# Row roots off GpSimd, g scaled after its product, and one wide comparison for the destination one-hots of a piece batch

**Profile.** One profiled execution on the slowest core, in us unless ns is written; L12 is line 12 of the kernel. 1 busy time (PEld: TensorE's weight loads), 2 busy tenths in 40 slices (PEclk: granted clock), 3 DMA queues, 4 the chain that ended last, 5 costly groups with the idle time before them and its releaser, 6 DMA issues. The chain is left out here.

```text
span 1086.0 us, 19965 instructions
## 1 busy us (share of the span) xinstructions
PE 967.2 (89%) x7057; PEld 891.5 (82%) x7057; DVE 646.2 (60%) x1950; ACT 241.8 (22%) x727; POOL 755.9 (70%) x908
## 2 busy tenths in 40 slices
PE   7999799898889989889999988979998888889895
PEld 6888567788889989888988977879988888888884
DVE  3576433855656636646656534667777667666752
ACT  4555400121212212211211211312111111111111
POOL 4533277677777777777777777773777777777772
PEclk9999855698989979988988988989999999999998
DMA  6411233333333333333333333441333333333331
GB/s 204 133 52 56 69 107 104 90 107 107 107 112 108 108 110 109 105 113 107 106 112 109 106 108 111 133 126 48 113 110 115 114 112 113 111 110 106 113 112 53
DMA packets 60810, 115.34 MB, mean 106 GB/s; under 512 B 13414, under 2 KB 37867, under 8 KB 60715
## 3 DMA queue, kind: packets, MB, share of 16 engines
q0 software_dynamic: 34080, 93.11, 29.8%
q1 hardware_dynamic: 26442, 20.70, 6.0%
q10 hardware_dynamic: 192, 0.27, 0.1%
HBM read 101.00 MB, written 13.03 MB: 105 GB/s over the span
## 5 line engine op out<-in xcount | busy, mean ns | idle before, releaser
L636 POOL DMA_INDIRECT msgs<-msg_table,gidx x416 | 400.0, 962 | 142.0 <-issue 123.4
L653 POOL DMA_INDIRECT msgs<-g_table,got_i x294 | 282.3, 960 | 88.1 <-issue 85.1
L1662 PE MATMUL bank<-oh,msgs 128*128 128x80 f32 x1664 | 239.0, 306 | 32.0 <-DMA msgs<-msg_table,gidx 32.0
L1662 PEld LDWEIGHTS bank<-oh,msgs 128*128 128x128 f32 x1664 | 229.2, 221 | 41.4 <-DMA msgs<-msg_table,gidx 31.4
L1799 PE MATMUL bank<-oh,msgs 128*128 128x128 f32 x1176 | 152.7, 280 | 38.0 <-DMA msgs<-g_table,got_i 30.0
L1799 PEld LDWEIGHTS bank<-oh,msgs 128*128 128x128 f32 x1176 | 141.0, 193 | 49.9 <-issue 33.5
L1323 DVE TENSOR_SCALAR shared<-bank,near_dst 128x128 f32<-128x128 f32 x225 | 77.2, 343 | 102.8 <-PE bank L1812 102.4
L1174 DVE TENSOR_TENSOR aggT<-aggT,bank 128x160 f32 x52 | 16.6, 318 | 155.3 <-PE bank L1662 155.3
L1825 PE MATMUL bank<-e_mem,shared 128*128 128x128 f32 x900 | 104.9, 275 | 0.0
L1825 PEld LDWEIGHTS bank<-e_mem,shared 128*128 128x128 f32 x900 | 102.8, 192 | 0.1
L1329 DVE TENSOR_SCALAR oh<-bank,got_s,got_w 128x128 f32<-128x128 f32 x294 | 99.1, 402 | 0.0
(11 more groups left out here) (278 smaller groups left out, 1175.9 us busy)
## 6 DMA issues: line engine op xcount, KB each, us to landing
msgs<-msg_table,gidx POOLq DMA_INDIRECT x416, 2.8
msg_table<-yrow SPq DMA_DIRECT2D x50, 128.0 KB, 1.7
msgs<-g_table,got_i POOLq DMA_INDIRECT x294, 2.8
g_table<-aggT SPq DMA_DIRECT2D x25, 128.0 KB, 2.6
out_dram<-ih_raw SPq DMA_DIRECT2D x12, 256.0 KB, 2.4
xr<-in_x_dram SPq DMA_DIRECT2D x1, 1792.0 KB
shared<-g_table SPq DMA_DIRECT2D x9, 128.0 KB, 2.6
xr<-in_x_dram SPq DMA_DIRECT2D x1, 896.0 KB, 5.4
```

The lines of the kernel that those rows point to most:

```text
L636: pool.indirect_dma_start(msgs[:, b, j, :], None, msg_table, bass.IndirectOffsetOnAxis(ap=gidx[:, t:t + 1], axis=0)).then_inc(s_gathered[b ...
L653: pool.indirect_dma_start(slot_msg[:, 3 * (c % 6) + n, :], None, table, bass.IndirectOffsetOnAxis(ap=got_i[:, t:t + 1], axis=0)).then_inc( ...
L1662: last = pe.matmul(bank[b][:, k * P:k * P + width], msgs[:, b, j, k * P:(k + 1) * P], oh[:, b, j, 0:width], start=(j == 0), stop=(j == GRO ...
```

**Old kernel.**

- median of 3 runs: 1087.24 us (1086.93 to 1087.46)
- profiled execution, its time / its span: 1087.69 us / 1086.0 us
- TensorE matmul busy: 967.2 us (89%)
- VectorE busy: 646.2 us (60%)
- ScalarE busy: 241.8 us (22%)
- GpSimd busy: 755.9 us (70%)
- granted TensorE clock, mean: 0.918
- window 200 to 600 us: TensorE busy, clock: 366.4 of 400 us, 0.90 to 0.91
- window 760 to 1040 us: TensorE busy, clock: 252.0 of 280 us, 1.00

**Task.**

```python
h = jnp.maximum(_layernorm(x), 0.0)
msgs = edge_nn(h[src], W_rel[r], b_rel[r])          # per relation r, two relus
agg = segment_sum(msgs, dst)
x = x + MLP(gated_cell(agg))                        # node tiles: gates, cell, W1, W2, W3
h = jnp.maximum(_layernorm(x), 0.0)
aggr = segment_sum(edge_weight[:, None] * h[src], dst) + (1.0 + eps) * h
r = jnp.maximum(jnp.maximum(aggr @ W1 + b1, 0.0) @ W2 + b2, 0.0)
mean, var = r.mean(1), r.var(1) + 1e-10
x = x + (r - mean) * scale * rsqrt(var) + offset
```

**Patch.** The second normalization no longer multiplies by its root before the product. `norm_row1` subtracts the mean and applies ReLU; g is scaled by the root of its row after the product, in place, by a new ScalarE instruction (`scale_rows`), which the store of g and `own_rows` wait for. GpSimd takes these roots for up to five tiles at once. The roots of the last step leave GpSimd: ScalarE takes a square root (`row_deviation`), VectorE the reciprocal and one Newton step (`row_root`, four instructions). `pairs` makes all destination one-hots of a piece batch with one comparison. A few VectorE items are reordered.

```diff
-        ROWS_DONE = [CHUNK_END[1] + 9] + ...
+        ROWS_DONE = [CHUNK_END[1] + 10] + ...
+        ROOTS = [(0, 5), (5, 10), (10, 15), (15, 20), (20, 22), (22, 24), (24, NT)]
+        SCALE_AT = {(9 + n, 3): (n,) for n in range(15)}
+        SCALE_AT.update({(24, 0): (15, 16), (24, 2): (17,), (24, 3): (18,), (25, 3): (19,)})
 # sync: store_g
-                sp.wait_ge(s_grow, w + 1)
+                sp.wait_ge(s_scaled, w + 1)
 # GpSimd
             def root(n):
-                pool.wait_ge(s_veps, n + 1)
-                pool.tensor_tensor(rstd[:, 1:2], veps[:, 1:2], minus_half[:, 0:1], ALU.pow).then_inc(s_rstd, 1)
+                a, b = ROOTS[n]
+                pool.wait_ge(s_veps, b)
+                pool.tensor_tensor(rstd_g[:, a:b], veps_g[:, a:b], minus_half[:, 0:1].to_broadcast([P, b - a]), ALU.pow).then_inc(s_rstd, 1)
-            def row_root(p):
-                pool.wait_ge(l_veps, p + 1)
-                wait(pool, l_out, p)
-                pool.tensor_tensor(rstd[:, 0:n], veps[:, 0:n], minus_half[:, 0:n], ALU.pow).then_inc(l_rstd, 1)
...
-                        if b == 1 and i > LAG:
-                            root(i - LAG - 1)
+                        for n, (_, end) in enumerate(ROOTS):
+                            if (i, b) == (end + LAG, 1):
+                                root(n)
...
-                    for after, w in ((2, NT - 3), (6, NT - 2), (10, NT - 1)):
+                    for after, n in ((4, 5), (7, 6)):
                         if c == after:
-                            root(w)
-                    for p in range(NPT - 1):
-                        if c == ROWS_DONE[p]:
-                            if p == 0:
-                                pool.wait_ge(s_hrow1, NT)
-                            row_root(p)
 # ScalarE
             def norm_row1(w):
-                act.wait_ge(s_nbias, w + 1)
+                act.wait_ge(s_mean, w + 1)
                 act.activation(hrow[:, :], ..., ACT.Relu,
-                               bias=nbias[:, 1:2], scale=rstd[:, 1:2]).then_inc(s_hrow1, 1)
+                               bias=minus_mean[:, 0:1]).then_inc(s_hrow1, 1)
+            def scale_rows(w, roots):
+                act.wait_ge(s_grow, w + 1)
+                act.wait_ge(s_rstd, roots)
+                g = aggT[:, :, bass.ds(w * P, P)]
+                act.activation(g, g, ACT.Copy, scale=rstd_g[:, bass.ds(w, 1)]).then_inc(s_scaled, 1)
+            def row_deviation(p):
+                n = pair_rows(p)
+                act.wait_ge(l_veps, p + 1)
+                wait(act, l_rstd, p)
+                act.activation(deviation[:, 0:n], veps[:, 0:n], ACT.Sqrt).then_inc(l_deviation, 1)
 # VectorE: stats also writes minus_mean and veps_g; finish_scale and its calls are gone
-            def finish_scale(v):
-                dve.wait_ge(s_rstd, v + 1)
-                dve.scalar_tensor_tensor(out=nbias[:, 1:2], in0=mv[:, 1, 0:1], scalar=-1.0, in1=rstd[:, 1:2], ...)
             def pairs(v, h):
-                for n in range(*PIECES[h]):
-                    dve.tensor_scalar(l_pair[:, n, 0, :], ramp, near_dst[:, n, v:v + 1], None, ALU.is_equal)
+                a, b = PIECES[h]
+                shape = [P, b - a, P]
+                dve.tensor_tensor(l_pair[:, a:b, 0, :], ramp.unsqueeze(1).to_broadcast(shape),
+                                  near_dst[:, a:b, v:v + 1].to_broadcast(shape), ALU.is_equal)
+                for n in range(a, b):
                     last = dve.tensor_scalar(l_pair[:, n, 1, :], ramp, near_src[:, n, v:v + 1], near[:, 1, n, v:v + 1], ALU.is_equal, ALU.mult)
+            def row_root(p):
+                dve.wait_ge(l_deviation, p + 1)
+                dve.reciprocal(row_rstd[:, 0:n], deviation[:, 0:n]).then_inc(l_newton, 1)
+                dve.scalar_tensor_tensor(out=correction[:, 0:n], in0=row_rstd[:, 0:n], scalar=-0.5, in1=veps[:, 0:n], op0=ALU.mult, op1=ALU.mult)
+                dve.tensor_tensor(correction[:, 0:n], correction[:, 0:n], row_rstd[:, 0:n], ALU.mult)
+                dve.scalar_tensor_tensor(out=row_rstd[:, 0:n], in0=correction[:, 0:n], scalar=1.5, in1=row_rstd[:, 0:n], op0=ALU.add, op1=ALU.mult)
             def add_rows(p):
+                row_root(p)
 # VectorE, between the aggregations
                 pairs(0, 2)
-                finish_scale(w)
                 chunk_one_hot(7)
+                chunk_one_hot(8)
                 own_part(w)
-                dve.wait_ge(s_nbias, NT)
-                for c in range(8, NCHUNK):
+                dve.wait_ge(s_mean, NT)
+                for c in range(9, NCHUNK):
```

More of the change, by code:

```diff
@@ L211, in gnn_kernel @@
         rstd = sb("rstd", [P, 2])
-        nbias = sb("nbias", [P, 2])
+        veps_g = sb("veps_g", [P, NT])
+        rstd_g = sb("rstd_g", [P, NT])
+        minus_mean = sb("minus_mean", [P, 1])
+        deviation = sb("deviation", [P, 2])
+        row_rstd = sb("row_rstd", [P, 2])
+        correction = sb("correction", [P, 2])
         hrow = sb("hrow", [P, D])
@@ L262, in gnn_kernel @@
         s_mv_of = sem("s_mv_of"); s_mrs0 = sem("s_mrs0"); s_nbias0 = sem("s_nbias0")
-        s_stats = sem("s_stats"); s_aggr = sem("s_aggr"); s_veps = sem("s_veps"); s_rstd = sem("s_rstd"); s_nbias = sem("s_nbias")
+        s_stats = sem("s_stats"); s_aggr = sem("s_aggr"); s_veps = sem("s_veps"); s_rstd = sem("s_rstd"); s_mean = sem("s_mean"); s_scaled = sem("s_scaled")
         s_hrow = sem("s_hrow"); s_tr = sem("s_tr"); s_hT = sem("s_hT"); s_a = sem("s_a"); s_mid = sem("s_mid")
@@ L295, in gnn_kernel @@
         l_rT = sem("l_rT"); l_prod = sem("l_prod"); l_r = sem("l_r"); l_stats = sem("l_stats")
-        l_aggr = sem("l_aggr"); l_veps = sem("l_veps"); l_rstd = sem("l_rstd")
+        l_aggr = sem("l_aggr"); l_veps = sem("l_veps"); l_rstd = sem("l_rstd"); l_deviation = sem("l_deviation"); l_newton = sem("l_newton")
         l_q = sem("l_q"); l_out = sem("l_out")
@@ L380, in gnn_kernel @@
         TILES_USED = [CHUNK_END[v] - CHUNK_AT[v] for v in range(NT)]
-        ROWS_DONE = [CHUNK_END[1] + 9] + [CHUNK_END[2 * p + 1] + 7 for p in range(1, (NT + 1) // 2 - 1)]
+        ROWS_DONE = [CHUNK_END[1] + 10] + [CHUNK_END[2 * p + 1] + 7 for p in range(1, (NT + 1) // 2 - 1)]
         IN_SLOT = [16 * sum(len(CHUNKS[m][1]) for m in range(c % 6, c + 1, 6)) for c in range(NCHUNK)]
@@ L394, in wait @@
                 e.wait_ge(signal, n)
+        ROOTS = [(0, 5), (5, 10), (10, 15), (15, 20), (20, 22), (22, 24), (24, NT)]
+        ROOT_OF = [n for n, (a, b) in enumerate(ROOTS) for _ in range(a, b)]
+        SCALE_AT = {(9 + n, 3): (n,) for n in range(15)}
+        SCALE_AT.update({(24, 0): (15, 16), (24, 2): (17,), (24, 3): (18,), (25, 3): (19,)})
+        assert [v for at in sorted(SCALE_AT) for v in SCALE_AT[at]] == list(range(20))
         def pair_rows(p):
@@ L612, in root, with root_of_tile @@
             def root(n):
-                pool.wait_ge(s_veps, n + 1)
-                pool.tensor_tensor(rstd[:, 1:2], veps[:, 1:2], minus_half[:, 0:1], ALU.pow).then_inc(s_rstd, 1)
-            def row_root(p):
-                pool.wait_ge(l_veps, p + 1)
-                wait(pool, l_out, p)
-                n = pair_rows(p)
-                pool.tensor_tensor(rstd[:, 0:n], veps[:, 0:n], minus_half[:, 0:n], ALU.pow).then_inc(l_rstd, 1)
+                a, b = ROOTS[n]
+                pool.wait_ge(s_veps, b)
+                pool.tensor_tensor(rstd_g[:, a:b], veps_g[:, a:b], minus_half[:, 0:1].to_broadcast([P, b - a]), ALU.pow).then_inc(s_rstd, 1)
+            def root_of_tile(w):
+                col_w = bass.ds(w, 1)
+                pool.wait_ge(s_veps, w + 1)
+                pool.tensor_tensor(rstd_g[:, col_w], veps_g[:, col_w], minus_half[:, 0:1], ALU.pow).then_inc(s_rstd, 1)
             def tables_done():
@@ L654, in _ @@
                                                 bass.IndirectOffsetOnAxis(ap=got_i[:, t:t + 1], axis=0)).then_inc(l_got[c % 6], 16)
-                    for after, w in ((2, NT - 3), (6, NT - 2), (10, NT - 1)):
+                    for after, n in ((4, 5), (7, 6)):
                         if c == after:
-                            root(w)
-                    for p in range(NPT - 1):
-                        if c == ROWS_DONE[p]:
-                            if p == 0:
-                                pool.wait_ge(s_hrow1, NT)
-                            row_root(p)
-                for p in range(NPT):
-                    if p == NPT - 1 or ROWS_DONE[p] >= NCHUNK:
-                        row_root(p)
+                            root(n)
             with pool.Else():
@@ L679, in _ @@
                 with pool.Fori(0, NT) as w:
-                    root(w)
+                    root_of_tile(w)
                 pool.wait_ge(s_gstored, 16 * NT)
@@ L804, in node_tile @@
                     g_rows(v)
+                    scale_rows(v, v + 1)
                 if w is not None:
@@ L875, in _ @@
                         mlp2(w)
+                    for v in SCALE_AT.get((i, 0), ()):
```

(66 more changed lines are left out.)

**Outcome.** The kernel now needs 2.3% less time.

The changed kernel took 1061.5 us (median of 4, 1059.96 to 1062.35) beside 1087.09 us before on the same chip: ratio 0.9767, 95% interval 0.9750 to 0.9784, so 25.6 us less. The profiled execution had a span of 1060.3 us at a mean granted clock of 0.917 (0.918 before). The forecast was 1063 us.

What follows compares the result with a forecast made beforehand. GpSimd's gathers were taken to pace both aggregations. The terms 6.5 - 3 + 14.6 + 7 - 0.7 summed to 24 us saved, so 1063 us, between 1056 and 1073 us.

Steps and rivals of the forecast that it cites:

- First aggregation, 6 to 7 us from five wide roots in place of 22: First aggregation: 22 roots, 12.8 us, become five wide ones of 1.2 us, about 6 us; 6 to 7 us saved.
- VectorE's wait of 6.2 us for the last tile's root goes: Between the aggregations: VectorE, with the one-hots behind it, stands 6.2 us until the last tile's root; that wait goes.
- GpSimd will wait about 3 us for a variance: Between the aggregations: the last tile's root moves forward to chunk 7, so GpSimd waits perhaps 3 us for its variance.
- both aggregations go at the pace of the gathers: Both aggregations: GpSimd's 416 and 294 gathers, 0.96 us each, set the pace; time lost between them is on the path.
- The first row root's wait of 14.6 us goes: Second aggregation: the first row root's 14.6 us hold on GpSimd goes, nearly all kept since the ring should free in time.
- Eleven more row roots, 7 us: Second aggregation: eleven more row roots of 0.75 us, less 0.1 us of issue that they hide, give 7 us.
- The end gains nothing and loses 0.7 us to four small instructions: After the last gather: square root and four small instructions replace one root, about 0.7 us more; no gain.
- The strongest way to the other side: Second aggregation: TensorE granted clock 0.90 instead of 1.00, 28 us more work, about 1091 us; chance of slower 0.04.
- TensorE as the limit for part of the way: TensorE takes over as the limit for part of the way, giving 1070 us; no chance of its own given.

**Why the prediction was right, and which of its steps were not.**

The main cause is GpSimd: its gathers pace most of both aggregations, and it lost less time to roots, to waits for their inputs, and to its drain at the end. The changed kernel took 1061.5 us instead of 1087.1 us, where 1063 us was forecast. With the roots of the last step put back on GpSimd and the rest kept, it took 1075.2 us, so that part is worth 13.7 us. The rest, about 12 us, was not run alone; it belongs to the scaling of g after its product, with its wide roots and its changed order. An estimate from the traces puts 5 to 6 us of it in the first aggregation, and most of the remainder on a wait of VectorE between the two aggregations, which taken alone out of the kernel before gave 7.7 us. With the narrow comparisons put back the kernel took 1062.7 us, the same within the intervals. In what follows gathers are counted: the 417th is the first of the second aggregation, the 710th the last. From the 417th to the 471st the kernel gained 2.8 us less than forecast, and behind the last gather 4.4 us more; that the total came out within 2 us is in part luck.

*First aggregation, 6 to 7 us from five wide roots in place of 22.* Right. A root over five columns took 1.21 us, as estimated (1.2), and the second aggregation's first gather started at 664.8 us instead of 669.7. That start scatters by some microseconds from one kernel to the next; the mean of five kernels with wide roots was 662.8 us and of three without 669.1 us, 6.3 us apart. No run made this change alone. The step counted only how long the roots last. In the two traces a root of one column stretches the distance from gather to gather from 1.26 to 1.74 us, one of five columns to 2.37 us, and the fifth wide root covers only two tiles and stretches it to 1.88 us; from these an estimate is 22 times 0.48, less 4 times 1.11 and 0.62, 5.5 us.

*VectorE's wait of 6.2 us for the last tile's root goes.* Right, and more important than the sum made it, for it entered there only as a condition. In the kernel before, with only that root moved two chunks forward, the time fell by 7.7 us: the one-hot for which TensorE waited 6.8 us came sooner, so did everything behind it, and GpSimd's wait for the first row variance shrank from 14.6 to 4.7 us.

*At the roots of the last tiles of g, moved forward to chunks 4 and 7, GpSimd will wait about 3 us for a variance, and that comes off the gain.* Wrong twice. The step read the variance of the last tile, but the root after chunk 4 needs the one of the tile before it, and waited 7.75 us for it; the last one did not wait. And it took every microsecond that GpSimd loses as lost at the end. With both roots taken later this wait was gone, and the kernel still took 1062.0 us: GpSimd came to a full ring of six chunks and waited 9.2 us for free slots instead of 2.4, and TensorE, which no longer waited for gathered rows, waited 4.6 us for the rows of its first dense product instead and began it only 0.6 us sooner. From the first dense product (713 us) to about 775 us TensorE has a backlog and sets the pace (it was busy for all 39 us from 736 to 775 us in the changed kernel). So the right price of the step was next to nothing, and "both aggregations go at the pace of the gathers" holds only outside of this stretch.

*The first row root's wait of 14.6 us goes, nearly all of it kept, because TensorE is ahead by then.* The wait went, but the kernel kept less of it. From the 441st to the 471st gather the changed kernel is 15.5 us quicker, one root of 0.8 us among them, with no wait for a slot of over 0.3 us; but GpSimd had lost 6.7 us from the 417th to the 441st, in the wait above. From the 417th to the 471st it gained 8.8 us, where this step and the one above gave 11.6; and without that wait, with both roots later, the gain was no larger than 9.5 us at the 481st (98.6 us before, 89.1 with them later). With that wait priced at nothing, this term should have been about 9 us. That TensorE is ahead was needed too. In the kernel before, with that root alone moved three chunks later, the time fell by 5.8 us only, as GpSimd then waited 4.0 and 2.2 us for slots. Nor did the wait need the root to leave GpSimd: with it there, after the rest of the change and with VectorE's row statistics one chunk later, it waited 1.0 us.

*Eleven more row roots, 7 us.* Somewhat low. Between the 471st gather and the last the changed kernel is 8.3 us quicker: ten roots, not eleven, at 0.63 us net, and 2.1 us for which the tenth had waited for its variance near the end of the gathers. The forecast counted only the largest of four waits for a row variance; the two others, 3.5 and 5.9 us, stood behind the last gather.

*The end gains nothing and loses 0.7 us to four small instructions.* Wrong. The arithmetic of the last tiles did become 1.2 us longer, but the end of the span, counted from the last gather, became 3.7 us shorter. Before the change, GpSimd's last instruction was the root of the last tile, and its drain at the program's end took 8.25 us from there and ended last, 4.4 us after all other engines had reached theirs. Afterwards it has nothing to do behind the gathers, and drains while the last tiles are computed. One root put back at that place, that delays no gather and feeds nothing, raised the ratio to before by 0.0046, 5 us, with a drain of 8.55 us that ended last. The Trainium skill ("VectorE: DVE Perf Modes", section "The DRAIN you can't avoid") puts the drains of the runtime's own preamble and postamble at about 12 ns on all five engines. The drains here stand under the kernel's last line, and no run shows whether they are of that kind: SyncE's took 13 ns, GpSimd's 8252 ns.

In sum, the steps gave 6.5, -3, 14.6, 7 and -0.7 us; read off the two traces they were 4.9, -6.7, 15.5, 8.3 and 3.7 us, 25.7 us together. The -6.7 and the 15.5 belong together: with both roots later and no such wait, the gain from the 417th to the 481st gather was 9.5 us instead of 8.9.

*The strongest way to the other side*, TensorE granted a lower clock once its waits are gone, did not come: the clock was 1.00 from 736 to 826 us and 0.99 from 826 to 1016 us, and in the first aggregation 0.92 and 0.90 in the two windows where it was 0.90 and 0.91.

*TensorE as the limit for part of the way*, priced at 1070 us, is what the stretch up to about 775 us is. It made GpSimd's 7.75 us wait free, and it kept the gain up to the 471st gather at 8.8 us, 2.8 us under the forecast; behind it the gathers set the pace again, so it cost no more.

How one gather is read: its record lasts 0.95 us and the row lands 2.8 us after the issue. By the Trainium skill ("Perfetto Trace Analysis", section "DMA Instruction — SWDGE (GPSIMD)"), the profile's end of such a DMA is the end of making its descriptors, not of moving the data. The trace agrees: the row lands well after its record has ended, and the next gather starts before that, 1.26 us from gather to gather wherever nothing holds them up.

**What to carry to other kernels.**

Where one in-order engine issues all gathers, price everything else on it by what it does to the next gather, its waits above all; but check at each place whether the consumer has a backlog: here a wait of 7.75 us was free, and one of 14.62 us was worth 5.8 us when it alone was taken away. An instruction that stalls a third engine can matter more through what depends on the backlog than through its own length: one root moved two chunks forward in an otherwise unchanged kernel gave 7.7 us. And look at which engine's drain ends last, since work that GpSimd does last may be paid for with its drain as well.

**What the hardware showed that was not expected.**

- GpSimd's drain at the program's end took 8.25 us behind a last root, in the kernel before and in three variants, and 8.55 us in a fourth, where the other engines' took 12 to 81 ns. With a gather as GpSimd's last instruction, in the changed kernel and two variants, it ended 8 us after that gather did.
- A power over columns on GpSimd took 0.58 us for one, 0.72 us for two (1.03 us at one place) and 1.21 us for five, so five tiles' roots in one instruction cost 1.21 us instead of 2.9 us.
- VectorE's comparison with a broadcast column for each piece took 0.69 us for four pieces in one instruction, and four single ones took 1.37 us (343 ns each). Its 36 us of relief moved the kernel by nothing that can be measured.
